# Writing out the looped wide tiles of a routed feed-forward stage

## What was changed

The loop is replaced by its 12 bodies, on all four engines: the program has the 23 tiles one after another. `i` is always 0, so that addresses, register indices and waits are constants. `follows` is now true for every tile but the first: the first tile of each pair takes its expert's number from the register that the tile before it had filled, where it read it again at each pass of the loop. The expert itself is still read from the table at run time.

```diff
-        LOOPW = (WIDE - RR - 1) // RR
-        def routed_tiles(eng, body):
-            with eng.Fori(0, LOOPW) as i:
-                for j in range(RR):
-                    body(i, j, j % RR > 0)
-            for j in range(LOOPW * RR, WIDE):
-                body(0, j, j > LOOPW * RR)
-            for j in range(WIDE, TILES):
-                body(0, j, True)
+        def routed_tiles(body):
+            for j in range(TILES):
+                body(0, j, j > 0)
...
-            routed_tiles(sp, sbody)
+            routed_tiles(sbody)
...
-            routed_tiles(pe, rbody)
+            routed_tiles(rbody)
...
-            routed_tiles(act, rbody)
+            routed_tiles(rbody)
...
-            routed_tiles(v, rbody)
+            routed_tiles(rbody)
```

## The computation

```python
# T = 2048 tokens, D = 256, F = 1024, E = 8 routed experts, 2 shared, top 2
raw = einsum('bsd,ed->bse', x, centroids)
_, top_idx = top_k(sigmoid(raw + routing_bias), 2)
combine = ...                       # softmax of the two gathered scores
h_sh = gelu(einsum('bsd,nfd->bsnf', x, Wfc_sh))
shared_out = einsum('bsnf,ndf->bsd', h_sh, Wproj_sh)
h_r = gelu(einsum('bsd,efd->bsef', x, Wfc_r))
expert_out = einsum('bsef,edf->bsed', h_r, Wproj_r)
routed_out = einsum('bsed,bse->bsd', expert_out, combine)
return x + shared_out + routed_out
```

## Where the time went without the edit

| what | before |
|---|---|
| time, median of 3 | 519.38 us |
| profiled execution, its time | 520.13 us |
| its span | 518.4 us |
| PE busy | 482.1 us (93%) |
| PE weight load busy | 368.4 us (71%) |
| DVE busy | 267.8 us (52%) |
| ACT busy | 263.1 us (51%) |
| POOL busy | 155.2 us (30%) |
| chain that ended last, PE | 79% |
| L793 (`rup`) on that chain | 21% |
| L810 (`rdown`) on that chain | 20% |

### One profiled run, no edit

The page is one execution under the profiler, slowest core; times in us unless marked ns, Lnnn a source line. Parts: engine busy times, 40 slices in busy tenths (PEclk is TensorE's granted clock), DMA queues, the critical chain, the costliest instruction groups (busy, mean ns, idle before and its releaser), DMA issues.

```text
span 518.4 us, 10829 instructions
## 1 busy us (share of the span) xinstructions
PE 482.1 (93%) x3700; PEld 368.4 (71%) x3701; DVE 267.8 (52%) x596; ACT 263.1 (51%) x517; POOL 155.2 (30%) x262
## 2 busy tenths in 40 slices
PE   5999967989988999999999999999999999999983
PEld 4566743556655666668888888888989987775662
DVE  3865898466558998756333233333223222224665
ACT  1455251426435888866554545555545544445440
POOL 2650000658300687633111121111110011006772
PEclk9999988899989999999999999999999999999997
DMA  7923553104211586452011111111110121102443
GB/s 230 349 77 109 176 164 108 40 29 120 69 34 58 143 276 194 143 165 82 22 45 58 40 45 56 40 47 54 40 51 32 32 62 33 32 23 83 143 148 126
DMA packets 31805, 48.96 MB, mean 94 GB/s; under 512 B 5908, under 2 KB 16180, under 8 KB 31768
## 3 DMA queue, kind: packets, MB, share of 16 engines
q1 hardware_dynamic: 25032, 36.85, 22.3%
q0 software_dynamic: 5072, 11.47, 7.8%
q10 hardware_dynamic: 1664, 0.15, 0.2%
HBM read 37.79 MB, written 10.66 MB: 93 GB/s over the span
## 4 chain that ended last, share of the span: by engine, by line
PE 79%; DVE 11%; ACT 3%; issue 3%; POOL 2%; DMA 2%; SPq 0%; POOLq 0%; DVEq 0%
PE ps L793 21%; PE ps L810 20%; PE ps L712 13%; PE ps L732 11%; PE ps L588 3%; PE ps L605 2%; PE ps L747 2%; DVE xres L1408 1%; DVE xres L1237 1%; PE ps L559 1%; POOL rt L514 1%; PE ps L655 1%; DVE hs L1266 1%; ACT hs L965 1%; ACT ps L962 1%
## 5 line engine op out<-in xcount | busy, mean ns | idle before, releaser
L1266 DVE SCALAR_TENSOR_TENSOR hs<-ps,hs 128x512 f16<-128x512 f32 (+1 forms) x156 | 100.3, 643 | 212.6 <-ACT hs L965 212.4
L962 ACT ACTIVATE ps<-ps 128x512 f32<-128x512 f32 (+1 forms) x156 | 84.9, 544 | 119.1 <-PE ps L712 71.0
L793 PE MATMUL ps<-rt,wr 128*128 128x256 f16 (+1 forms) x1104 | 121.1, 257 | 3.9 <-issue 2.6
L965 ACT ACTIVATE hs<-ps 128x512 f16<-128x512 f32 (+1 forms) x156 | 87.1, 559 | 63.9 <-PE ps L810 61.7
L810 PE MATMUL ps<-wr,hs 128*128 x936 | 117.0, 273 | 0.1
L793 PEld LDWEIGHTS ps<-rt,wr 128*128 x1104 | 97.6, 98 | 18.3 <-issue 7.1
L810 PEld LDWEIGHTS ps<-wr,hs 128*128 128x128 f16 x936 | 88.9, 98 | 12.4 <-issue 0.6
L506 POOL DMA_INDIRECT rt<-yn_d,gidx x39 | 37.7, 966 | 182.6 <-PE ps L747 175.8
L712 PE MATMUL ps<-xt,wr 128*128 128x512 f16 x192 | 50.4, 404 | 2.3 <-DVE xt L1260 2.3
L494 POOL DMA_INDIRECT tok_d<-tok,place x32 | 35.9, 1122 | 47.1 <-DVE place L1365 37.6
L732 PE MATMUL ps<-wr,hs 128*128 128x256 f16 x384 | 47.6, 274 | 2.2 <-DVE xres L1408 2.2
(11 more groups left out here) (224 smaller groups left out, 439.8 us busy)
## 6 DMA issues: line engine op xcount, KB each, us to landing
stage<-in_W SPq DMA_DIRECT2D x48, 256.0 KB, 2.9
wr<-in_W SPq DMA_DIRECT2D x32, 256.0 KB, 3.6
yslot_d<-stage SPq DMA_DIRECT2D x16, 256.0 KB, 2.1
xres<-in_x SPq DMA_DIRECT2D x4, 512.0 KB, 10.3
wr<-in_ctxT SPq DMA_DIRECT2D x4, 512.0 KB, 10.6
yn_d<-wr POOLq DMA_DIRECT2D x4, 512.0 KB, 3.5
out_y<-xres SPq DMA_DIRECT2D x3, 512.0 KB, 3.3
band_d<-wr SPq DMA_DIRECT2D x4, 320.0 KB, 2.2
```

Source lines behind the costliest of these rows:

```text
L793: last = mm(ps[:, n % RH, f * cols:(f + 1) * cols], wtile(w, a, k, (FU * g + f) * P, P), xst[:, j % RR, c, k, 0:cols], start=(m == 0), sto ...
L962: act.activation(ps[:, n % RH, 0:cols], ps[:, n % RH, 0:cols], ACT.Gelu, scale=1.0 / (SC * SC)).then_inc(s.g_ready, 1)
L965: act.activation(hs[:, n % RH, 0, 0:cols], ps[:, n % RH, 0:cols], ACT.Copy, scale=SC).then_inc(s.hi_done, 1)
L1266: v.scalar_tensor_tensor(out=hs[:, n % RH, 1, 0:cols], in0=ps[:, n % RH, 0:cols], scalar=SC, in1=hs[:, n % RH, 0, 0:cols], op0=ALU.mult, o ...
```

## On the chip

About level: a run takes 0.35% less time than it did.

The kernel took 518.65 us (median of 22 runs, 517.15 to 520.87) and the kernel before, run as often beside it, 520.42 us (518.71 to 522.52). The ratio is 0.9965, with a 95% interval of 0.9952 to 0.9979: about 1.8 us faster. The interval holds 0.997, so it is not settled that the gain is over 0.3%.

The account below looks back on a forecast made before the run. TensorE was taken to set the time through the routed tiles, with only its loop-turn losses recoverable. The 1.72 us saved from 519.38 us gave 517.66 us, predicted as 517.7 us, in 517.0 to 519.2 us.

Parts of the forecast that it names:

- The loss lies in TensorE's stream, the other engines' loops are off the path: Routed tiles: only what TensorE's stream loses at loop turns returns, 1.72 us; removing loops on ScalarE, VectorE and SyncE gains nothing.
- The size, 1.72 us from the pairs inside and behind the loop: Six looped passes: 132.70 us, against 6 x 21.83 = 130.98 us for written-out pairs, so 1.72 us comes back.
- The start of the first tile is set by the products and copies ahead of it and stays: First routed tile: its start depends on earlier products and copies, so the change wins nothing there.
- A turn costs because it "reads two expert numbers instead of one", where "a written-out tile reads one": Loop turns: TensorE jumps, reads two expert numbers and computes addresses; 22.13 us a pair against 21.83 us written out.
- The rival, a longer program that starves TensorE at each added tile: Ten added tiles: instructions run short, 0.75 us each; 5.8 us net, 525.2 us; slower by over 0.3% given 0.07.
- The time itself, 517.7 us: Whole kernel: 519.38 - 1.72 = 517.66 us, 0.33% less, range 517.0 to 519.2 us.

## Afterwards

### Why the prediction was right, and which of its steps were not

Main cause: at the head of each pass of the loop, TensorE's sequencer (which works off its instruction stream) had more to do than the matmuls already queued could cover: a jump, two reads of the expert table with their range checks, and register work for addresses and waits. What exceeded this cover stood as a pause. At the turns of the loop, writing the tiles out shortened the head below the cover; at the loop's start it shortened the pause. Pairs of wide tiles went from 22.13 us to 21.83 us at five turns (1.5 us), the pause at the loop's start from 0.71 to 0.24 us, and the time from 520.42 to 518.65 us, ratio 0.9965 (0.9952 to 0.9979). That the loss is at these heads is shown: with the loop kept and one read fewer at its head, pairs took 21.83 us too. The profile has no rows for register instructions, so the cover itself is inferred from how the losses add up.

- **The loss lies in TensorE's stream, the other engines' loops are off the path:** right. With only TensorE written out, the stretch of the routed tiles took 223.01 us, against 223.02 us with all four engines written out and 224.86 us before.
- **The size, 1.72 us from the pairs inside and behind the loop:** close to the 1.8 us measured, but partly by luck, since its errors went against each other. The turns gave 1.53 us. The 1.72 us took the first group of each pass, 1.48 us against 1.31 us, for a slower one. All groups are 1.47 to 1.48 us long in TensorE's timeline, and 0.16 us of each is overlapped where no pause stands ahead of it. So the six passes, counted from a group behind a pause, should have been held against 131.17 us (measured after the change) and not against 130.98 us; 0.19 us of the 1.72 us were not there to win. And the sum left out 0.47 us that came back at the entry and 0.15 us that the narrow tiles took more.
- **"The start of the first tile is set by the products and copies ahead of it and stays":** wrong. The chain of before named a VectorE split that ended 0.04 us before the group began, and I took this for the cause. After the change TensorE began this group while the same split was still running. The pause was the head of the first pass: 0.71 us before, 0.67 us with the jump alone removed, 0.24 us written out with constant addresses, none with the loop kept and one read fewer, 1.38 us with one read more.
- **A turn costs because it "reads two expert numbers instead of one", where "a written-out tile reads one":** the list of parts (jump, second read, addresses) was right, the comparison wrong. The tile right behind the loop also read two, since its body is entered with the loop's rule, and it started without a pause at 380.44 us. With the second read put back into the written-out tiles, the head of the second pair still had no pause. The parts show no price below the cover; past it, at the turns, they add up. Measured past it: a read 0.64 us, register work 0.37 us, the jump 0.26 us. Two reads with register work and no jump exceed the cover by 0.02 us, so with the jump 0.28 us: that is the 0.3 us of before. With the read taken out instead, the sum is 0.3 - 0.64 us, below zero, and the turn cost nothing (21.83 us a pair) with the jump in place. At the entry the sum does not come out: of a loss of 0.71 + 0.17 = 0.88 us one read fewer should leave 0.24 us, and it left none.
- **The rival, a longer program that starves TensorE at each added tile:** it did not come, as the written-out wide tiles of before had shown. The instruction queue q8 moved 12 packets in place of 2 between 248 and 380 us (12 too with TensorE alone written out, so they are TensorE's), with no pause at any of the added tiles behind the first. The 2 packets over six passes also show that the loop's turns did not fetch its body anew, so the jump's 0.26 us is not a fetch. The rival's price was too high as well: its 0.75 us a narrow tile took the first group of 1.13 us against 0.8 us of the chain, where TensorE's timeline has 1.00 and 1.07 us for the same groups next to it, behind no pause.
- **The time itself, 517.7 us:** 0.95 us too low, inside the range of 517.0 to 519.2 us. The gain came out within 0.1 us of the forecast; the time of before, a median of three runs (519.38 us), came out as 520.42 us over 22.

The Trainium skill, "Runtime: NRT & Kernel Launch", section "Instruction fetch mechanics", says that a taken branch whose target is outside the fetched window has to wait for a fetch, and that kernels prefer full unrolling for this reason among others. It also gives TensorE the largest instruction memory, 128 KiB. The packets above agree with a body that stayed in it: 2 over six passes of the loop, fewer than one a turn. The loop with one read fewer at its head took 518.15 us, ratio 0.9958 (0.9945 to 0.997) to the kernel before; so here the unrolling was not what the gain needed.

What stays open: how long the cover is in matmuls or instructions was not measured, only by how much each head exceeds it. Nor is it known why the entry loses more than a turn with the same two reads (0.41 us against none with constant addresses), and why one read fewer won more there than the price of a read. The prices past two reads come from one execution each; two traces whose entry had the same head (two reads, register-made addresses, no jump) had pauses of 0.67 and 0.73 us there, so 0.04 us between 0.71 and 0.67 us says nothing. The same mechanism would fit the pauses of 0.42 to 0.57 us at the narrow tiles, whose queued work is shorter; no run took a read away there.

### What to carry to other kernels

Before unrolling a loop on the engine that sets the time, compare the period inside it with that of the same work outside, and list what its sequencer does at the head of a pass; a value carried over the turn in a register can win as much as the unrolling, here a read of 0.64 us against a jump of 0.26 us. Such costs add up only past what the queued work covers, so that removing any one part may remove the whole loss, and the next one wins nothing. A releaser that the profile names for a wait of a fraction of a microsecond may have ended there by chance: see if the same work in another trace ended later and the wait didn't follow.

### What the runs showed of the hardware that was not expected

- A read of one number from on-chip memory into a TensorE register, with its range check, takes 0.64 to 0.65 us once it shows (heads of 3 and 4 reads lost 0.68 and 1.32 us with register-made addresses, 0.30 and 0.95 us with constant ones), and two of them with constant addresses hide wholly behind matmuls of the tile before (no pause at 361.04 us).
- The loop's step with its jump back over a body of two tiles costs 0.26 us there (0.94 us against 0.68 us with three reads at the head), and is invisible where the head is short: 21.83 us a pair with one read.
- Constant in place of register-made addresses at a head are worth 0.37 to 0.38 us (0.68 against 0.30 us, 1.32 against 0.95 us), more than the jump.
- A group of 12 matmuls is 1.47 to 1.48 us long in TensorE's timeline, and the next one starts 1.31 us after it. The chain of waits gives 1.31 us, and 1.48 us behind a pause, of 0.13 us and of 1.15 us alike; so a pause's true price is 0.17 us over its row.
